# Attention with an expert layer: where the weighted-values product stands in the matmul queue

## The chip, the cores and the metric

One core of one Trainium2 chip runs the whole kernel. The metric is the device time of one execution in microseconds. The engines have short names in the profile: PE is TensorE (matmuls; PEld is its loading of stationary operands, which overlaps), DVE is VectorE, ACT is ScalarE, POOL is GpSimd, SP is SyncE, which issues most of the transfers.

## The reference, cut to what matters

Sixteen batch entries ("batches" below) of 100 query rows and 722 context rows, width 512, 16 heads of 32; then a mixture of 8 experts, two for each row.

```
xn  = layernorm(x)
Q   = xn @ Wq.T + bq          K = ctx @ Wk.T + bk          V = ctx @ Wv.T + bv
P   = softmax(Q K.T / sqrt(32))            per head
x1  = x + tanh(g_xattn) * ((P V) @ Wo.T + bo)
out = x1 + tanh(g_ffn) * top-2 mixture over 8 experts (gelu, 512 -> 2048 -> 512) of layernorm(x1)
```

## The kernel before, in words

**Stages.** The kernel has an attention stage that walks the 16 batches one after the other, and an expert stage behind it. The change touches the attention stage alone.

**Tiling.** Products that need more precision than one reduced pass split each operand in a high and a low half (`kh`, `kl`) and add three products. The context of a batch is padded to 732 = 6 tiles of 122 keys. The 16 heads of a batch go in four *groups* of four heads (`g` = 0 to 3; `G` counts groups over the whole kernel). For a group the kernel needs: the scores of 6 key tiles by 400 columns (4 heads by 100 queries), their exponentials in the buffer `prob`, the *weighted values* (`prob` times `vv`, `weigh_values`, L489, 24 small matmuls of a 122x32 stationary operand that leave 48 records), the *sums* of the exponentials (`sum_probs`, L499, 4 such matmuls of `acc`, 8 records), and a division of the one by the other (`normalise`, L834 and L835). The largest score of each head, to be subtracted before the exponential, is found from a separate product one group ahead (`max_heads` L447 on PE, `head_max` L828 on DVE, `diagonal` L693 on ACT), and is spread over the partitions by `broadcast_shift` (L457 on PE, copied by ACT at L676).

**The matmul queue.** PE's order is written out by hand in `iteration`. While it works on the attention of batch b it also computes the keys and values of batch b+1: each half of the context makes 4 key *units* (L364 to L366) and 3 value units (L372 to L374) of 4 *chunks* each, a chunk being three matmuls. The chunks are dealt over the stretches between the attention products by `SHARES`; a group has 16 chunks of keys (g = 0 and 2) or 12 of values (g = 1 and 3). The order in a group is:

```
scores of tiles 0-3 | sums of the group before | chunks 0 | scores of tiles 4-5 | a small product
| chunks 1 | first two maxima | a small product | chunks 2 | last two maxima | chunks 3
| weighted values of this group | chunks 4 | broadcast of the shift
```

The small products are the transposes of x (L410) and the output product `out_product` (L509, g = 0), `gate_transposes` (L516), the query product (L422) and the gate product (L523, g = 1), `positions` (L530) and the query transposes (L431, g = 2). All of them write the bank `pt`, so each waits until the one before it has been read; `out_product` waits so for the DVE's copy `xtl` (L853), and for the quotient `ot` of the last group of the batch before. In the last batch there are no chunks.

**The other engines.** DVE subtracts the shift from the scores in three pairs of tiles (`shifted`, L810), which also sets the banks of the scores free; ACT takes the exponentials (L682). `shifted` of group G writes `prob`, so it waits for `pv_read`, the end of the weighted values of G-1. `max_heads` waits until all three pairs of the group are shifted. Then DVE divides (`normalise`), reduces the maxima (`head_max`, which frees the banks for the next two heads), makes the low halves of the keys (`key_lo`, L820, which sets a projection bank free), and does the small steps of the gate (`choices` L901 to L903, `slots_of` L913 to L918 in g = 3, between the second and the third maximum). POOL adds the six tiles of exponentials up in three instructions (`sum_tiles`, L1081, L1082, L1083), subtracts for the low half of the context (L1087) and lays the queries out (L1073).

Of the kernel before, what the change touches and what calls it, by code (L numbers as in the profile page):

```python
# [63 lines left out]
T_EPI = ["op", "rT", "rm", "pos"]  # L64


SHARES = ((2, 3, 2, 5, 4), (2, 2, 0, 4, 4), (2, 3, 5, 2, 4), (2, 2, 4, 2, 2))


def t_index(b, kind, name):  # L70
# [65 lines left out]
def attention_phase(nc, A, sems):  # L136
# [6 lines left out]
    with ExitStack() as ctx:  # L143
# [235 lines left out]
        def tensor(pe):  # L379
# [80 lines left out]
            def scores(G, g, par, pairs):  # L460

                if 0 in pairs:
                    wait(pe, qb_ready, G + 1)
                for pair in pairs:
                    if pair == 2:
                        wait(pe, s_used, NT * G + NR)
                    else:
                        wait(pe, max_used, GH * (G + 1))
                    for u in range(2):
                        t = 2 * pair + u  # L470
                        for k, (kk, qq) in enumerate(((kh, qbh), (kh, qbl), (kl, qbh))):
                            for r in range(NR):
                                at = slice(r * RK, (r + 1) * RK)
                                last = pe.matmul(s_bank(pair, r)[:, u * RQ:(u + 1) * RQ],  # L474
                                                 kk[par][at, g, t * KT:(t + 1) * KT],
                                                 qq[g % 2][at, :, :].rearrange("p h q -> p (h q)"),
                                                 start=(k == 0), stop=(k == 2), tile_position=(r * RK, 0))
                                if u == 1 and k == 2:
                                    last.then_inc(s_ready, 1)

            def weigh_values(b, G, par, c):
                if c == 0:
                    wait(pe, v_copy, 2 * HT * (b + 1))

                wait(pe, norm_step, N_NORM * G)
                wait(pe, p_ready, NT * (G + 1))
                for t in range(NT):
                    for h in range(GH):
                        last = pe.matmul(po[h * DK:(h + 1) * DK, 0:LQ],  # L489
                                         vv[par][:, t, c * P + h * DK:c * P + (h + 1) * DK],  # L490
                                         prob[0:KT, t, h * LQ:(h + 1) * LQ], start=(t == 0), stop=(t == NT - 1),
                                         tile_position=(0, h * DK))
                last.then_inc(pv_read, 1)

            def sum_probs(G):

                wait(pe, sum_step, N_SUM * (G + 1))
                for h in range(GH):
                    last = pe.matmul(po[h * DK:(h + 1) * DK, P:P + LQ], ones[0:KT, 0:DK],  # L499
                                     acc[:, 0, h * LQ:(h + 1) * LQ], start=True, stop=True,  # L500
                                     tile_position=(0, h * DK))
                last.then_inc(pv_done, 1)
# [39 lines left out]
            def iteration(b, kind, par):  # L542
                more, prev = kind != "last", kind != "first"
                for g in range(NG):
                    G = NG * b + g
                    unit = pe_units(pe, b + 1, g // 2) if more else None
                    base = UK * (g % 2)

                    def next_max(j):
                        if g < NG - 1:  # L550
                            max_heads(G + 1, par, g + 1, j)
                        elif more:
                            max_heads(G + 1, 1 - par, 0, j, nxt=b + 1)

                    def project(stretch):
                        if more:
                            for at in range(sum(SHARES[g][:stretch]), sum(SHARES[g][:stretch + 1])):
                                unit(base + at // DC, (at % DC,))

                    scores(G, g, par, (0, 1))  # L560
                    if g or prev:
                        sum_probs(G - 1)
                    project(0)
                    scores(G, g, par, (2,))
                    if g == 0 and more:
                        x_transposes(b, kind, b + 1)
                    if g == 1 and prev:
                        gate_transposes(b, kind, b - 1)
                    if g == 2 and prev:
                        positions(b, kind, b - 1)  # L570
                    project(1)
                    next_max(0)
                    if g == 0:
                        if prev:
                            out_product(b, kind, b - 1)
                        else:
                            bias_product(b, kind)
                    if g == 1 and more:
                        q_product(b, kind, b + 1)
                    if g == 2 and more:  # L580
                        q_transposes(b, kind, b + 1)
                    project(2)
                    next_max(1)
                    if g == 1 and prev:
                        gate_product(b, kind, b - 1)
                    project(3)
                    weigh_values(b, G, par, g)
                    project(4)
                    if g < NG - 1 or more:
                        broadcast_shift(b, kind, f"bc{g}", G + 1)  # L590

# [25 lines left out]
                iteration(2 * i + 1, "mid", 1)  # L617
            iteration(B - 2, "mid", 0)
            iteration(B - 1, "last", 1)
            sum_probs(NG * B - 1)  # L620
            out_product(B, "epi", B - 1)
            gate_transposes(B, "epi", B - 1)
# [170 lines left out]
        def vector(dve):  # L793
# [37 lines left out]
            def normalise(G, c):  # L831
                dve.wait_ge(pv_done, G + 1)
                s = Chain(dve, norm_step, N_NORM * G)
                s.link(dve.reciprocal(rden[:, :], po[:, P:P + LQ]))  # L834
                s.then(dve.tensor_tensor(ot[:, c, :], po[:, 0:LQ], rden[:, :], ALU.mult))  # L835
# [96 lines left out]
            def iteration(b, kind, par):  # L932
                more, prev = kind != "last", kind != "first"
                skip = not more or isinstance(b, int) and b == B - 2
                for g in range(NG):
                    G = NG * b + g
                    keys = more and g % 2 == 0

                    def next_max(h):
                        if g < NG - 1:  # L940
                            head_max(G + 1, h, par)
                        elif more:
                            head_max(G + 1, h, 1 - par)

                    shifted(G, (0, 1))
                    shifted(G, (2,))
                    if g == 0 and more:
                        x_lo(b, kind, b + 1)
                    if g or prev:
                        normalise(G - 1, (g - 1) % NG)  # L950
                    if g == 2 and prev:
                        chosen = choices(b, kind, b - 1)
                    next_max(0)
                    next_max(1)
                    if keys:
                        key_lo(b + 1, g // 2, 0, 1 - par)
                    if g == 3 and prev:
                        slots_of(chosen, b - 1)
                    if g == 2 and more:
                        q_split(b, kind, b + 1)  # L960
                        key_lo(b + 1, g // 2, 1, 1 - par)
                    if g == 0 and not prev:
                        output_bias()
                    next_max(2)
                    if g == 0 and prev:
                        residual(b, kind, b - 1)
                    next_max(3)
                    if g == 0 and prev:
                        ln2_stats(b - 1)
                    if keys and g == 0:  # L970
                        key_lo(b + 1, g // 2, 1, 1 - par)
                    if keys:
                        key_lo(b + 1, g // 2, 2, 1 - par)
                    if g == 1 and prev:
                        gate(b, kind, b - 1)
                    if g == 2 and prev:
                        gate_weights(b - 1)
                        choose(chosen)
                    if g == 3 and not skip:
                        ln1_stats(b + 2)  # L980
                    if g == 3 and prev:
                        keep_choices(b - 1)
                    if keys:
                        key_lo(b + 1, g // 2, 3, 1 - par)
# [722 lines left out]
```

## Time and profile before

| what | us |
|---|---|
| three runs, median (lowest, highest) | 1923.46 (1921.63, 1925.79) |
| the profiled execution, its own time | 1920.14 |
| its span from first to last instruction | 1918.6 |
| attention of the 14 middle batches, from 131.94 to 1104.70 in the trace | 972.76 |
| PE busy in the span | 1742.0 (91%) |
| DVE, ACT, POOL busy in the span | 982.5, 856.0, 1059.2 |

PE is the engine that is busy nearly all of the time; the mean of its granted clock is 0.964 of full speed. Busy times of other engines tell little by themselves: what matters is for which of their results PE stands still. The timeline views give the start of each instruction and its length; "x48" is a run of 48 records merged into one line; what stands in brackets is idle time of that engine ahead of the instruction and who ended it.

### The profile page before, as it was taken

The numbers are of one execution on the slowest core, as the hardware profiler recorded it, in microseconds if no ns is written. First come the engines' busy times: TensorE is split into PE (matmuls) and PEld (weight loads), VectorE is DVE, ScalarE is ACT, GpSimd is POOL, SyncE is SP. The second block draws the span as 40 slices with busy tenths as digits, with TensorE's granted clock in tenths as the row PEclk, the third lists the DMA queues.
The fourth block names the chain that finished last, engine by engine and source line by source line (L and its number), as shares of the span: only waits on it lengthen the run. The fifth ranks groups of instructions, "written<-read, shape, count | busy, mean of one in ns | idle before, by whom it ended". The sixth has DMA issues, their size and how long they took to land.

```text
span 1918.6 us, 37631 instructions
## 1 busy us (share of the span) xinstructions
PE 1742.0 (91%) x13506; PEld 1408.8 (73%) x13507; DVE 982.5 (51%) x2157; ACT 856.0 (45%) x1485; POOL 1059.2 (55%) x787
## 2 busy tenths in 40 slices
PE   6999999999999999999999972999999999999990
PEld 5677667667777667767766751988999899898880
DVE  3555566566566566566656673234323342433425
ACT  3444445445555454444544450345344453544420
POOL 2354555554555465455455462567565585766764
PEclk9999999999999999999999985999999999999995
DMA  5221222223123123123122033345344364544545
GB/s 201 80 62 38 91 80 70 69 69 95 44 69 99 39 69 103 36 77 95 58 81 69 14 115 130 127 156 194 134 157 143 125 205 167 186 159 147 194 119 180
DMA packets 103422, 208.37 MB, mean 109 GB/s; under 512 B 11344, under 2 KB 62224, under 8 KB 102652
## 3 DMA queue, kind: packets, MB, share of 16 engines
q1 hardware_dynamic: 90364, 173.96, 28.1%
q0 software_dynamic: 10880, 28.34, 4.8%
q10 hardware_dynamic: 2048, 4.33, 0.7%
q8 instruction: 84, 1.38, 0.3%
q14 instruction: 46, 0.38, 0.1%
HBM read 149.03 MB, written 57.54 MB: 108 GB/s over the span
## 4 chain that ended last, share of the span: by engine, by line
PE 78%; DVE 9%; issue 6%; ACT 5%; DMA 2%; POOL 1%; DVEq 0%; POOLq 0%; ACTq 0%; SPq 0%
PE ph L1368 17%; PE py L1381 6%; PE py L1380 6%; PE py L1382 6%; PE pa L372 5%; PE psc L474 5%; PE pa L374 4%; PE pa L373 4%; PE pa L364 4%; PE pt L509 4%; PE po L489 3%; PE pa L365 3%; PE pa L366 3%; PE pt L422 2%; ACT prob L682 2%
## 5 line engine op out<-in xcount | busy, mean ns | idle before, releaser
L1530 POOL TENSOR_TENSOR wl<-wraw,wh 128x1024 fp32r<-128x1024 f32 x172 | 409.0, 2398 | 172.7 <-ACT wh L1410 168.2
L1465 DVE CAST hh<-ph 128x384 fp32r<-128x384 f32 x176 | 98.2, 558 | 406.5 <-ACT ph L1425 406.5
L1081 POOL TENSOR_TENSOR acc<-prob 122x800 f32<-122x800 f32 x64 | 121.8, 1902 | 305.9 <-ACT prob L682 304.5
L682 ACT ACTIVATE prob<-prob,mkey 122x400 f32<-122x400 f32 x384 | 217.2, 619 | 113.8 <-DVE prob L810 113.8
L1368 PE MATMUL ph<-xh,wh 128*128 128x384 f32 (+1 forms) x704 | 224.4, 319 | 10.9 <-issue 10.9
L1425 ACT ACTIVATE ph<-ph,b 128x384 f32<-128x384 f32 x176 | 97.6, 554 | 301.8 <-PE ph L1368 301.6
L810 DVE TENSOR_TENSOR prob<-psc,shift 122x400 f32<-122x400 f32 x256 | 134.9, 569 | 178.2 <-PE psc L474 177.8
L1368 PE MATMUL ph<-xh,wl 128*128 128x384 f32 (+1 forms) x704 | 224.1, 318 | 0.0
L1368 PE MATMUL ph<-xl,wh 128*128 128x384 f32 (+1 forms) x704 | 223.5, 317 | 0.0
L364 PE MATMUL pa<-ch,wkh 128*128 128x366 f32 x512 | 193.0, 377 | 32.6 <-DVE kl L820 19.1
L1380 PE MATMUL py<-wh,hh 128*128 128x512 f32 x464 | 183.4, 395 | 2.6 <-DVE hl L1467 2.6
L1381 PE MATMUL py<-wl,hh 128*128 128x512 f32 x464 | 182.9, 394 | 0.0
L1382 PE MATMUL py<-wh,hl 128*128 128x512 f32 x464 | 182.7, 394 | 0.0
L1410 ACT ACTIVATE wh<-wraw 128x1024 fp32r<-128x1024 f32 x172 | 178.6, 1050 | 0.0
L828 DVE CUSTOM_DVE_ANT_0 junk<-pm,mrow 100x732 bf16<-100x732 f32 x128 | 117.8, 920 | 117.1 <-PE psc L447 107.6
L365 PE MATMUL pa<-cl,wkh 128*128 128x366 f32 x512 | 171.2, 334 | 0.0
L366 PE MATMUL pa<-ch,wkl 128*128 128x366 f32 x512 | 170.5, 333 | 0.0
L372 PE MATMUL pa<-wvh,ch 128*122 128x512 f32 x384 | 164.8, 429 | 0.3 <-ACT vv L658 0.3
L653 ACT ACTIVATE kh<-pa,bk 128x366 fp32r<-128x366 f32 x128 | 71.7, 561 | 179.7 <-PE pa L366 179.7
L374 PE MATMUL pa<-wvl,ch 128*122 128x512 f32 x384 | 151.6, 395 | 0.0
L373 PE MATMUL pa<-wvh,cl 128*122 128x512 f32 x384 | 151.4, 394 | 0.0
L693 ACT ACTIVATE diag<-ident,mx 100x100 fp32r<-100x100 f32 x256 | 92.0, 375 | 132.7 <-DVE mx L828 132.6
(183 smaller groups left out, 3959.7 us busy)
## 6 DMA issues: line engine op xcount, KB each, us to landing
wraw<-in_W SPq DMA_DIRECT2D x176, 512.0 KB, 4.4
expert_slots<-zero SPq DMA_DIRECT2D x32, 1024.0 KB, 9.7
craw<-in_ctx SPq DMA_DIRECT2D x16, 732.0 KB, 5.5
craw<-in_ctx SPq DMA_DIRECT2D x16, 712.0 KB, 5.4
xr<-expert_slots SPq DMA_DIRECT2D x10, 768.0 KB
expert_slots<-y POOLq DMA_DIRECT2D x7, 768.0 KB, 4.0
xn<-in_x SPq DMA_DIRECT2D x16, 200.0 KB
x<-in_x SPq DMA_DIRECT2D x16, 200.0 KB
```

The costliest lines, as they stand in the source:

```text
L364: pe.matmul(o, wh, ch[half][:, c, :], start=(c == 0), stop=False)
L365: pe.matmul(o, wh, cl[half][:, c, :], start=False, stop=False)
L366: last = pe.matmul(o, wl, ch[half][:, c, :], start=False, stop=(c == DC - 1))
L372: pe.matmul(o, xh, wvh[:, c, :], start=(c == 0), stop=False)
L373: pe.matmul(o, xl, wvh[:, c, :], start=False, stop=False)
L374: last = pe.matmul(o, xh, wvl[:, c, :], start=False, stop=(c == DC - 1))
L682: act.activation(prob[0:KT, t, :], prob[0:KT, t, :], ACT.Exp, bias=mkey[:, bass.ds(NT * b + t, 1)], scale=SCALE).then_inc(p_ready, 1)
L1368: last = pe.matmul(ph[j % PH][:, 0:cols], w, x[:, c, 0:cols], start=(k == 0), stop=(k == 3 * DC - 1))
L1380: pe.matmul(py[:, s, :], h_h, wh[j % RING][:, 1, :], start=a, stop=False)
L1381: pe.matmul(py[:, s, :], h_h, wl[j % RING][:, 1, :], start=False, stop=False)
L1382: last = pe.matmul(py[:, s, :], h_l, wh[j % RING][:, 1, :], start=False, stop=b)
L1530: pool.tensor_tensor(wl[j % RING][:, :, :], wraw[(j // 2) % RAW][:, :, j % 2, :], f32(wh[j % RING][:, :, :]), ALU.subtract).then_inc(e_lo, 1)
```

## The change

`weigh_values` of group G-1 is issued in group G, behind the scores of tiles 0 to 3 and directly ahead of `sum_probs`, for the values of groups 0, 1 and 3 (those of group 3 go into group 0 of the next batch, those of the very last group behind the last iteration). Group 2 keeps its own `weigh_values` where it was, so it issues two. `SHARES` has four stretches for the groups that lost theirs; the sum of each stays 16 or 12. On DVE, `normalise` moves ahead of the third pair of `shifted`, and the second `key_lo` of group 0 moves ahead of the third and fourth maximum. No instruction is added or left out.

```
-SHARES = ((2, 3, 2, 5, 4), (2, 2, 0, 4, 4), (2, 3, 5, 2, 4), (2, 2, 4, 2, 2))
+SHARES = ((3, 5, 2, 6), (2, 4, 0, 6), (2, 3, 5, 2, 4), (2, 3, 3, 4))
...
                     scores(G, g, par, (0, 1))
+                    if g in (1, 2):
+                        weigh_values(b, G - 1, par, g - 1)
+                    elif g == 0 and prev:
+                        weigh_values(b - 1, G - 1, 1 - par, NG - 1)
                     if g or prev:
                         sum_probs(G - 1)
...
                     project(3)
-                    weigh_values(b, G, par, g)
-                    project(4)
+                    if g == 2:
+                        weigh_values(b, G, par, g)
+                        project(4)
                     if g < NG - 1 or more:
                         broadcast_shift(b, kind, f"bc{g}", G + 1)
...
             iteration(B - 1, "last", 1)
+            weigh_values(B - 1, NG * B - 1, 1, NG - 1)
             sum_probs(NG * B - 1)
...
                     shifted(G, (0, 1))
+                    if g or prev:
+                        normalise(G - 1, (g - 1) % NG)
                     shifted(G, (2,))
                     if g == 0 and more:
                         x_lo(b, kind, b + 1)
-                    if g or prev:
-                        normalise(G - 1, (g - 1) % NG)
...
                     if keys:
                         key_lo(b + 1, g // 2, 0, 1 - par)
+                    if g == 0 and more:
+                        key_lo(b + 1, g // 2, 1, 1 - par)
...
-                    if keys and g == 0:
-                        key_lo(b + 1, g // 2, 1, 1 - par)
```

## Rows read from the trace of the kernel before

**Rows 1.** The page's chain that ended last, by engine.
```profile
PE 78%; DVE 9%; issue 6%; ACT 5%; DMA 2%; POOL 1%; DVEq 0%; POOLq 0%; ACTq 0%; SPq 0%
```
**Rows 2.** Windows: length, busy time (instructions) of PE, PEld, DVE, ACT, POOL; clock, DMA, GB/s.
```profile
131.94:1104.70 972.76, 921.87 (x8625) 690.02 (x8624) 613.51 (x1468) 477.71 (x937) 514.58 (x486) 0.99 0.22 67
1104.70:1142.58 37.88, 27.66 (x328) 19.36 (x327) 25.48 (x62) 19.50 (x39) 26.69 (x25) 0.77 0.43 145
```
**Rows 3.** Waits of PE from 80 to 1080: total us, times, longest.
```profile
PE pt L509 <- DVE ot L835: 25.7, 14, 1.9
PE pa L364 <- DVE kl L820: 14.3, 28, 0.5
PE pt L422 <- ACT x2t L670: 6.8, 14, 0.5
```
**Rows 4.** Timeline of PE around weighted values between chunks (start, length, instruction, records).
```profile
514.20 0.39 PE L373 MATMUL pa<-wvh,cl 128*122 128x512 f32 x1
514.43 0.40 PE L374 MATMUL pa<-wvl,ch 128*122 128x512 f32 x1
514.75 1.24 PE L489 MATMUL po<-prob,vv 122*32 122x100 f32 x48
515.92 0.50 PE L372 MATMUL pa<-wvh,ch 128*122 128x512 f32 x1
```
**Rows 5.** Timeline of PE in a group 2: the sums, the next chunk, the first maxima.
```profile
520.55 0.38 PE L499 MATMUL po<-acc,ones 122*32 122x100 f32 x8
520.86 0.43 PE L364 MATMUL pa<-ch,wkh 128*128 128x366 f32 x1
...
524.94 0.41 PE L447 MATMUL pm<-kh,qbh 64*100 64x366 f32 x1
```
**Rows 6.** Timeline of DVE in the same group.
```profile
520.11 1.06 DVE L810 TENSOR_TENSOR prob<-psc,shift 122x400 f32<-122x400 f32 x2 [6.40 <-PE psc L474]
521.08 1.05 DVE L810 TENSOR_TENSOR prob<-pm,shift 122x400 f32<-122x400 f32 x2
...
523.96 0.78 DVE L834 RECIPROCAL rden<-po 128x100 f32<-128x100 f32 x1
...
524.95 0.15 DVE L901 TENSOR_TENSOR slot<-pt,seen 100x8 f32<-100x8 f32 x1
```
**Rows 7.** Timelines of a group 0: the output product on PE; `xtl` on DVE.
```profile
765.48 3.68 PE L509 MATMUL pt<-wo,ot 128*100 128x512 f32 x8 [1.86 <-DVE ot L835]
...
763.87 0.57 DVE L853 TENSOR_TENSOR xtl<-pt,xth 128x400 fp32r<-128x400 f32 x1 [1.69 <-ACT xth L662]
```
**Rows 8.** Timeline of a group 0 with a lower clock on PE, and one window of it.
```profile
626.01 5.37 PE L509 MATMUL pt<-wo,ot 128*100 128x512 f32 x8 [1.86 <-DVE ot L835]
...
628.00:630.00 2.00, 2.00 (x3) 0.65 (x3) 0.15 (x1) 0.05 (x1) 0.98 (x1) 0.50 0.00 0
```
**Rows 9.** Timeline of a group 3: DVE, the last diagonal on ACT, the broadcast on PE.
```profile
541.08 0.92 DVE L828 CUSTOM_DVE_ANT_0 junk<-pm,mrow 100x732 bf16<-100x732 f32 x1 [0.22 <-PE psc L447]
...
542.76 0.45 DVE L913 TENSOR_TENSOR skv<-sk,slot 100x64 f32<-100x64 f32 x1
...
543.51 1.64 DVE L917 TENSOR_SCALAR gone<-rankv,cum 100x8 f32<-100x8 f32 x1
...
547.38 0.38 ACT L693 ACTIVATE diag<-ident,mx 100x100 fp32r<-100x100 f32 x1 [0.46 <-DVE mx L828]
...
548.57 0.35 PE L457 MATMUL pt<-diag,onesr 100*128 100x400 f32 x1
```
**Rows 10.** Timeline of POOL in the same group 3: second and third addition.
```profile
543.22 1.91 POOL L1082 TENSOR_TENSOR acc<-acc,prob 122x800 f32<-122x800 f32 x1
545.20 1.08 POOL L1083 TENSOR_TENSOR acc<-acc 122x400 f32<-122x400 f32 x1
```
**Rows 11.** Timeline of another group 3: first addition on POOL, `skv` on DVE.
```profile
958.20 1.91 POOL L1081 TENSOR_TENSOR acc<-prob 122x800 f32<-122x800 f32 x1 [3.55 <-ACT prob L682]
959.46 0.74 DVE L913 TENSOR_TENSOR skv<-sk,slot 100x64 f32<-100x64 f32 x1
```

## The prediction

> **What bounds the kernel now.** I read the page's chain of waits first: 78% of it is PE [rows 1]. Then the windows by stretch: in the 14 middle batches PE is busy 921.87 of 972.76 us, in the last batch, which has no chunks, 27.66 of 37.88 up to its last broadcast [rows 2]. So in the middle batches a step of PE is worth its own length, the other engines count only where PE waits for them, and in the last batch the chain through DVE counts. Then PE's waits, which repeat in each middle batch [rows 3]: 1.87 us ahead of the output product in group 0, 0.5 for a key's low half in group 0 and again in group 2, 0.48 ahead of the query product in group 1. Last the timelines, for what a switch of shape costs and for what stands behind each wait. Times below are those of the trace, moved by what the change moves; W is `weigh_values`.
>
> **1. W next to the sums.** Chunk matmuls start 0.23 us apart (514.20, 514.43) [rows 4]. Behind the last one a next chunk would have started at 514.66, but W stands there and it starts at 515.92, and its first matmul takes 0.50 instead of 0.40: W costs PE 1.26 + 0.10 = 1.36. Start to start W takes 1.17, the sums 0.31 (520.55 to 520.86) [rows 4, 5], for 48 and 8 records: (1.17 - 0.31) / 40 = 0.0215 us a record. In front of the sums W adds its records alone, 48 x 0.0215 = 1.03, since the switches there are already paid by the sums. Saving 1.36 - 1.03 = 0.33 us each. Of 48 moved W, 45 stood between chunks (three in each of 15 batches): **-14.9 us**. The nearest other case would be that a run costs the same wherever it stands: 0 is the bound on that side.
>
> **2. What W now holds up.** DVE's first shift waits for W. In group 2 it started at 520.11 [rows 6]. Now W starts where the sums did, 520.55, and ends 1.24 later at 521.79; the shift starts at about 521.84, 1.73 late. Two pairs take 0.97 each (520.11 to 521.08), then comes the moved division, 0.99 (523.96 to 524.95), then the third pair, 1.06: all shifted at 525.8 to 525.9. PE's first maxima, which need this, come at 524.94 + 1.03 = 525.97 [rows 5]. Covered, by under 0.1 us. Groups 0 and 1 get three and two chunks more ahead of their first maxima (1.5 and 1.4 us), so there the cover is 1.4 us or more. Group 3 has no W in front and its third pair waits for PE's scores anyway, so the division fits. I take 0, bounds 0 and +4 us (0.3 us in each middle batch).
>
> **3. The output product.** It waits 14 times, 25.7 us in all, for the division [rows 3], which stood behind the third pair and behind `xtl`. The division now goes ahead of both. Late next is `xtl` itself, since its bank `pt` is the one that the product writes: it ended at 763.87 + 0.57 = 764.44 and waits for ACT, whose exponentials come 1.73 late with the shifts, so at 766.17. PE was there at 765.48 - 1.86 = 763.62 and comes 1.03 (W) and three key chunks (1.5) later, 766.15 [rows 7]. With the way of a semaphore 0.1 us is left: **-24.2 us**.
>
> **4. The two short waits.** The second key's low half in group 0 goes ahead of two maxima and the residual: half of the 28 waits go, **-7.0**; the other half, in group 2, move along with PE. In group 1 the query product now comes after two more chunks: its 0.48 goes, and a new 0.1 appears ahead of the gate transposes, because ACT's layer norm is 1.73 late: **-5.4** [rows 3].
>
> **5. The clock.** In 5 of the 14 middle batches PE's granted clock is at its lower level, 1.2 GHz instead of 2.4, behind the 1.86 us idle ahead of L509: clock 0.50 in that window, and the same product takes 5.37 instead of 3.68 [rows 7, 8]. Nine batches with the same idle show no drop. Without the idle these go: 5 x 1.69 = **-8.4**.
>
> **6. Group 3 loses its cover.** W and its stretch stood between the last maxima and the broadcast. Without it PE is at the broadcast at 548.57 - 1.36 = 547.21, and the last diagonal ended at 547.38 + 0.38 = 547.76 [rows 9]: 0.6 us of wait at least. But the third chunk ahead of the first maxima also makes these 0.70 late, and DVE was waiting for them (541.08, idle 0.22). So L913 comes at 543.46 instead of 542.76, and POOL's second addition runs from 543.22 to 545.13 [rows 9, 10]. Before, L913 met the first addition and took 0.45, to end at 543.21, just as L1082 began; in another batch, where the first addition was late and ended at 960.11, it took 0.74 and ended at 960.20 [rows 11]. Two lengths, one end: it waits for POOL's instruction. L917 does the same: 1.64 us, from 543.51 to 545.15, where L1082 ends at 545.13. So now L913 waits until 545.20 and L917, 0.30 behind it, meets L1083 (545.20, 1.08) and waits until about 546.3. Before, L917 ended at 545.15: 1.15 us late, and the third and fourth maximum with it. The last diagonal ends at 548.91, the broadcast at 548.95: PE waits 1.74 us, 14 times: **+24.4**.
> The other reading of these rows is that POOL only slows L913 by some share; then L917 still ends with L1082 and the wait is 0.6. The Trainium skill speaks for the first: in "SBUF — State Buffer", section "Who interferes with whom", a DVE instruction with two SBUF inputs and a GpSimd one that reads SBUF can't run together, and the later one "fully blocks". By that rule the sum comes out as below, by the other reading as in the first rival.
>
> **7. The clock again.** The new idle of 1.74 us is near the old one of 1.86, so I take the share of these, 5 of 14, at 1.69: **+8.4**. Bounds: none (-8.4) and all 14 (+15.2).
>
> **8. The last batch.** No chunks cover W there: in groups 0 to 2 the chain goes from shift over maxima to broadcast, and the first shift is 1.73 late and the third pair up to 2.7. Against that the old W in front of the broadcast goes, up to 1.36. Between 0.5 and 2.7 a group I take 1.7, as DVE's lateness is what lies on the chain: **+5**, bounds +1.5 and +8.
>
> **The sum:** -14.9 - 24.2 - 7.0 - 5.4 - 8.4 + 24.4 + 8.4 + 5 = **-22.1 us**. DMAs, SP's queue and POOL's order are not touched; POOL's additions end some 2.8 us later in groups 0 to 2, and the sums are read a whole group later. The expert stage is the same code. The profiled execution took 1920.14 (span 1918.6), so it gives 1898.0; its time lies 3.3 under the median of the runs shown, and against that median, 1923.46, the sum gives 1901.4.
>
> **The rivals.**
> - *L913 slips through*, in front of L1082 or beside it. PE then waits 0.6 in group 3 (8.4 in all instead of 24.4) and nothing drops the clock: -22.1 - 16.0 - 8.4 = -46.5, **1877 us**. For it: L913 misses POOL's gap by only 0.24 us. Against: the starts repeat from batch to batch within 0.05 us, and one batch in 14 had its additions 0.26 late.
> - *The join saves nothing*, the change doesn't do what it says: each run costs 1.36 wherever it stands. +14.9, **1916 us**. For it: nothing in the trace shows W behind scores. Against: the 0.0215 us a record.
> - *DVE becomes the bound: slower.* Place: W's end to the third shift in groups 0 to 2. If the cover of step 2 fails as in the last batch, 1.7 x 3 x 14 = +71, **1973 us**. It decides from 1.9 us of new wait a batch, where the 22.1 and 3.8 more are gone. Against: over 1.4 us of cover in two of the groups; for: under 0.1 in the third.
>
> **How the numbers follow.** Forecast 0.63, first rival 0.17, second 0.09, third 0.05, a mixture that ends near no change 0.06. The forecast's own range is 1888 to 1916 (the bounds of steps 2, 7 and 8, not all at once). The first rival lies below it and has to be in: 1874 to 1916. A measurement tells about 0.2%, 3.8 us, from no change: faster 0.91, within that 0.04, slower 0.05. The predicted time is 1901.
>
> **What would show it.** In PE's waits: L509 at 0.1 to 0.2 us each (or gone) and for `xtl`; L422 for `x2t` gone; 14 waits for `kl` instead of 28; a new one, L457 for the diagonal, 14 times 1.7. Runs of 48 L489 records directly behind L474, with L499 at their end. L913 at some 1.7 us and L917 at 0.8. Wrong it would be if L457 waits 0.6 (first rival), if L489 still adds 1.36 (second), or if L447 waits for `prob` in groups 0 to 2 (third).

## The result, and the profile after

The changed kernel took 1909.41 us (median), against 1923.38 for the kernel before: ratio 0.9926, 95% interval 0.991 to 0.9943. It is some 14 us faster. One of its four executions took 4066.0 us, in the slow state, and counts in that median but not in the ratio; the other three took 1907.51, 1907.69 and 1911.13. The forecast was 22.1 us faster, 1901, with a range from 1874 to 1916. The profiled execution took 1911.13, with a span of 1909.6 instead of 1918.6, and is the longest of these three, so its stretches sum to 9.0 and not to 14.

The windows by stretch (length, busy us and count of PE, PEld, DVE, ACT, POOL, granted clock, DMA share, GB/s), to be read against [rows 2]:
```profile
128.72:1083.00 954.28, 915.29 (x8625) 701.11 (x8624) 617.53 (x1469) 475.40 (x938) 515.21 (x488) 0.99 0.23 69
1083.00:1133.58 50.58, 35.84 (x375) 26.06 (x376) 25.31 (x62) 19.66 (x39) 26.62 (x25) 0.60 0.29 101
```
The 14 middle batches went from 972.76 to 954.28, 18.5 us less. The last batch up to its last broadcast went from 37.88 to 50.58, 12.7 more. The first batch is 2.7 shorter, the start 0.5, and from the last broadcast to the end both kernels take 776.0.

PE's waits between 80 and 1080 (total us, times, longest), against [rows 3]:
```profile
PE pt L457 <- ACT diag L699: 19.8, 13, 1.6
PE pa L364 <- DVE kl L826: 7.4, 15, 0.5
PE pt L523 <- ACT qs L672: 3.8, 14, 0.3
PE pt L509 <- DVE xtl L859: 2.6, 13, 0.2
```
The output product's 25.7 us have become 2.6 and are owed to `xtl`; half of the waits for `kl` are gone; the query product's wait is gone; and a new one stands first, the broadcast of group 3 waiting for the last diagonal.

From one broadcast to the next (worked out from the starts of L457 in each trace; "clean" is without a drop of the clock), the four groups of a middle batch took:

| us | group 0 | group 1 | group 2 | group 3 | sum |
|---|---|---|---|---|---|
| before, clean | 20.20 | 18.91 | 15.46 | 14.30 | 68.87 |
| forecast for after | 17.64 | 18.19 | 16.49 | 14.68 | 67.00 |
| after, clean | 17.92 | 18.34 | 16.46 | 14.66 | 67.38 |

The forecast row is not printed in the prediction; it is the old length of each group with the terms of steps 1 to 6 that fall into it. After, seven of the 14 group 0 are longer, 19.1 to 19.5, by a lower clock.

**W next to the sums.** PE's timeline in a group 2 of the changed kernel:
```profile
234.05 0.27 PE L474 MATMUL pm<-qbh,kl 64*122 64x200 f32 x2
234.25 1.24 PE L489 MATMUL po<-prob,vv 122*32 122x100 f32 x48
235.30 0.35 PE L499 MATMUL po<-acc,ones 122*32 122x100 f32 x8
235.59 0.43 PE L364 MATMUL pa<-ch,wkh 128*128 128x366 f32 x1
```
From the start of W to the start of the sums it is 1.05 us, where W between two chunks cost 1.36 [rows 4]. The sums start 1.25 us behind the start of the last score, and before 0.20 behind it: W adds 1.05, and no change of shape of its own.

**Group 3.** PE, DVE, ACT and POOL in one group 3, the answer to [rows 9, 10]:
```profile
190.55 1.90 POOL L1088 TENSOR_TENSOR acc<-acc,prob 122x800 f32<-122x800 f32 x1
190.80 1.73 DVE L919 TENSOR_TENSOR skv<-sk,slot 100x64 f32<-100x64 f32 x1
...
192.53 1.05 POOL L1089 TENSOR_TENSOR acc<-acc 122x400 f32<-122x400 f32 x1
192.82 0.79 DVE L923 TENSOR_SCALAR gone<-rankv,cum 100x8 f32<-100x8 f32 x1
...
195.84 0.38 ACT L699 ACTIVATE diag<-ident,mx 100x100 fp32r<-100x100 f32 x1 [0.46 <-DVE mx L834]
196.27 0.45 PE L457 MATMUL pt<-diag,onesr 100*128 100x400 f32 x1 [1.58 <-ACT diag L699]
```
L919 (L913 before) starts 0.25 us after POOL's second addition and takes 1.73 us for 100x64 elements: it ends at 192.53, just behind that addition, which ends at 192.45. L923 then meets the third addition and ends with it. In 13 of the 14 middle batches L919 takes 1.73 to 1.77 in this place. The fourteenth did the same work with POOL's second addition 0.26 late, and there L919 came in just ahead of the addition:
```profile
941.33 0.22 DVE L919 TENSOR_TENSOR skv<-sk,slot 100x64 f32<-100x64 f32 x1
941.39 1.94 POOL L1088 TENSOR_TENSOR acc<-acc,prob 122x800 f32<-122x800 f32 x1
...
941.84 1.51 DVE L923 TENSOR_SCALAR gone<-rankv,cum 100x8 f32<-100x8 f32 x1
...
946.01 0.45 PE L457 MATMUL pt<-diag,onesr 100*128 100x400 f32 x1 [0.80 <-ACT diag L699]
```
That group is 0.82 us shorter, 13.84 against 14.66, for a quarter of a microsecond in the start of one instruction: the first rival of the prediction, once in 14.

### The profile page after: what moved, and what is told of

The parts are those of the page before. It is cut to its first block, busy times and chain, and to the rows that moved or that the text cites. A ratio compares the mean times of both kernels' runs of the same rounds, so it can differ in the third digit from the quotient of the medians.

```text
span 1909.6 us, 37631 instructions
## 1 busy us (share of the span) xinstructions
PE 1743.4 (91%) x13506; PEld 1427.8 (75%) x13507; DVE 983.4 (51%) x2157; ACT 853.9 (45%) x1485; POOL 1060.3 (56%) x787
## 4 chain that ended last, share of the span: by engine, by line
PE 77%; DVE 8%; issue 7%; ACT 5%; DMA 2%; POOL 1%; DVEq 0%; POOLq 0%; ACTq 0%; SPq 0%
PE ph L1374 17%; PE py L1387 6%; PE py L1386 6%; PE py L1388 6%; PE psc L474 5%; PE po L489 4%; PE pa L364 4%; PE pa L372 3%; PE pt L509 3%; PE pa L365 3%; PE pa L366 3%; PE pa L374 3%; PE pa L373 3%; PE pm L474 2%; PE pt L422 2%
## 5 line engine op out<-in xcount | busy, mean ns | idle before, releaser
L1374 PE MATMUL ph<-xh,wh 128*128 128x384 f32 (+1 forms) x704 | 224.6, 319 | 12.4 <-issue 12.4
L1374 PEld LDWEIGHTS ph<-xh,wh 128*128 128x128 f32 x704 | 133.8, 190 | 21.3 <-issue 14.5
```

The source lines that it names most:

```text
L1374: last = pe.matmul(ph[j % PH][:, 0:cols], w, x[:, c, 0:cols], start=(k == 0), stop=(k == 3 * DC - 1))
```

## The experiments

Each is an edit of the changed kernel, unless it says otherwise, and its ratio is to the kernel before, on the same chip; the medians of before were 1922.74 (e2 to e5), 1921.02 (e1, e6, e7, e10) and 1920.78 (e8, e9). A difference between the times of two experiments of different groups carries the 1 to 2 us by which these differ.

**e1: the vector part alone.** The kernel before with the two moves on DVE; PE's order and the shares as before.
```
 shifted(G, (0, 1))
+if g or prev: normalise(G - 1, (g - 1) % NG)
 shifted(G, (2,))
 if g == 0 and more: x_lo(b, kind, b + 1)
-if g or prev: normalise(G - 1, (g - 1) % NG)
...
 if keys: key_lo(b + 1, g // 2, 0, 1 - par)
+if g == 0 and more: key_lo(b + 1, g // 2, 1, 1 - par)
...
-if keys and g == 0: key_lo(b + 1, g // 2, 1, 1 - par)
```


> The kernel before with the two moves on DVE alone (the division ahead of the third pair, the second key_lo of group 0 ahead of two maxima); PE's order and the shares as before. Theory (the wait of the output product was DVE's order; behind the division stands xtl, which W does not delay here): L509 waits 0.95 instead of 1.86 us, 12.7 us less; half of the kl waits go, 7 us less; the drops of the clock behind L509 become fewer, 0 to 8.4 us less: 1899 us, between 1893 and 1904. Rival (these waits only went because the chunks ahead of them came in): no gain, 1920 or more.

1893.31 us, ratio 0.9862 (0.9844 to 0.988), at the lower edge of the expected range. PE's waits between 140 and 1000:
```profile
PE pt L509 <- DVE xtl L853: 11.6, 12, 1.0
PE pa L364 <- DVE kl L820: 6.5, 13, 0.5
PE pt L422 <- ACT x2t L670: 6.3, 13, 0.5
```
L509 waits 0.97 and for `xtl`, as expected. The groups take 18.76, 18.91, 15.43 and 14.29, sum 67.39, and in none of the 14 middle batches is one longer: no drop of the clock, so all 8.4 us of these go. The result that matters: **these two moves alone give 28 us, the whole change 14**. The sum of a clean middle batch is the same with and without the move of W, 67.39 and 67.38. The move of W brought nothing there on balance, and it cost the seven drops (10.6 us) and a last batch of 50.58 us where e1's takes 41.64. The experiments that follow take the balance apart.

**e2: `slots_of` behind the maxima.** In group 3 DVE does the gate's small steps after the fourth maximum, not between the second and the third.
```
-if g == 3 and prev: slots_of(chosen, b - 1)
...
 next_max(3)
+if g == 3 and prev: slots_of(chosen, b - 1)
```


> The changed kernel (1909.4 us, 1911.1 in its profile) with slots_of in group 3 moved behind the fourth maximum on DVE, nothing else. Theory (what is left of the gain is lost at the broadcast of group 3, where the last diagonal is late because L919 and L923 wait for POOL's additions between the second and the third maximum): the 1.6 us wait of L457 goes in all middle batches, 19.8 us, and with it the clock drops that follow it (7 batches at 1.5 us): 1880 us, between 1876 and 1890. Rival (the stretch ahead of the broadcast is too short by itself, whatever DVE does in between): the third maximum comes at most 0.4 us earlier and the wait stays above 1 us: 1903 or more.

1874.67 us, ratio 0.9746 (0.9727 to 0.9764), below what was expected. The end of a group 3:
```profile
259.01 0.22 DVE L919 TENSOR_TENSOR skv<-sk,slot 100x64 f32<-100x64 f32 x1
...
259.52 0.23 DVE L923 TENSOR_SCALAR gone<-rankv,cum 100x8 f32<-100x8 f32 x1
...
259.95 0.35 PE L457 MATMUL pt<-diag,onesr 100*128 100x400 f32 x1
```
The same instructions now take 0.22 and 0.23, as POOL has just ended its third addition, and L457 doesn't wait. Group 3 takes 12.91 in all 14 batches, 1.75 less, and no group 0 is longer than 17.90: the seven drops are gone with the idle time. The middle batches are 36.5 us shorter (14 x 1.75 and seven drops of 1.5 make 35 of them), the last batch is 4.3 shorter (46.27 instead of 50.58), and what stands around them 1.3 longer: the 39.5 between the two profiled spans (1909.6 and 1870.1). Between the times of the runs it is 33 to 35.

**e3: one chunk moved back.** `slots_of` stays; the chunk that delayed the maxima of group 3 goes behind them.
```
-SHARES = ((3, 5, 2, 6), (2, 4, 0, 6), (2, 3, 5, 2, 4), (2, 3, 3, 4))
+SHARES = ((3, 5, 2, 6), (2, 4, 0, 6), (2, 3, 5, 2, 4), (2, 2, 3, 5))
```


> The changed kernel with SHARES of group 3 as (2, 2, 3, 5): one chunk goes from ahead of the first maxima to behind the last ones, so the maxima are as early as in the kernel before. Theory (the exclusive port): L919 then meets POOL's first addition instead of the second, takes 0.45 us, L923 ends with the second addition, and the broadcast waits 0.6 instead of 1.6 us: 14 us less, and fewer clock drops, 1890 us, between 1884 and 1897. Rival (POOL has no part; only the order of PE counts): maxima and PE's arrival move together by one chunk, 0.7 us earlier and 0 later, so the wait shrinks by 0.7 at most, 1900 us; or L919 still takes 1.7 us.

1884.65 us, ratio 0.9801 (0.978 to 0.9822), within the expected range.
```profile
255.38 0.46 DVE L919 TENSOR_TENSOR skv<-sk,slot 100x64 f32<-100x64 f32 x1
...
256.13 1.64 DVE L923 TENSOR_SCALAR gone<-rankv,cum 100x8 f32<-100x8 f32 x1
...
260.43 0.45 PE L457 MATMUL pt<-diag,onesr 100*128 100x400 f32 x1 [0.44 <-ACT diag L699]
```
L919 is back at 0.46 and L923 at 1.64, their old times [rows 9]. The wait is 0.44 instead of 1.58, more than the 0.7 that the chunk itself moves: POOL's additions are part of it. No drops here either. Two of the four numbers in one tuple were worth 23 to 25 us of this kernel.

**e4: the last batch as before.** W stays in its own group where there are no chunks.
```
-if g in (1, 2):
+if g in (1, 2) and more:
     weigh_values(b, G - 1, par, g - 1)
-elif g == 0 and prev:
+elif g == 0 and prev and more:
...
-if g == 2:
+if g == 2 or not more or (b == B - 2 and g == 3):
     weigh_values(b, G, par, g)
...
-weigh_values(B - 1, NG * B - 1, 1, NG - 1)
```


> The changed kernel with the weighted values of the last batch (and of group 3 of the one before it) back in their old place; the middle batches as changed. Theory (without chunks the moved product lies on DVE's chain, at half clock): the last batch's three broadcasts take 38 to 40 us again instead of 50.6, 11 to 12 us less: 1898 us, between 1895 and 1902. Rival (the last batch is longer because PE's clock fell there by chance of the phase, not by the order): no change, 1909, with the last batch still near 50 us.

1900.53 us, ratio 0.9881 (0.9862 to 0.9899), as expected. The last batch, same columns as above:
```profile
1083.49:1123.59 40.10, 29.32 (x327) 20.07 (x327) 25.47 (x60) 19.66 (x39) 26.37 (x25) 0.74 0.36 128
```
40.10 us instead of 50.58. Why it was so long shows in the changed kernel's group 0 of that batch, PE and DVE:
```profile
1086.22 2.23 PE L489 MATMUL po<-prob,vv 122*32 122x100 f32 x48
...
1088.67 1.06 DVE L816 TENSOR_TENSOR prob<-psc,shift 122x400 f32<-122x400 f32 x2 [5.60 <-PE po L489]
```
At the lower clock the scores and W take about twice their time (W 2.23 instead of 1.24), and here they stand on the chain: the first shift starts 5.2 us after the first score (1083.50). Before it was 1.02 (1104.98 to 1106.00), and with the prediction's 1.73 it would have been 2.75. In e2 PE has the same order in this group and ran at full clock: there it is 2.94, and the group takes 15.06 us instead of 19.46 (windows of group 0 of the last batch, e2 first, then the changed kernel; the clock is third from the end):
```profile
1046.39:1061.45 15.06, 8.72 (x110) 5.04 (x108) 10.19 (x26) 5.84 (x12) 8.28 (x8) 1.00 0.87 300
1083.00:1102.46 19.46, 13.98 (x109) 8.71 (x110) 8.66 (x19) 5.79 (x12) 7.97 (x7) 0.65 0.61 220
```
So the low clock in this group is some 4 of the 12.7 us by which the last batch had grown.

**e5: the sums apart from W.** The sums go behind the first stretch of chunks.
```
-if g or prev: sum_probs(G - 1)
 project(0)
+if g or prev: sum_probs(G - 1)
```


> The changed kernel with the sums behind the first stretch of chunks, the weighted values left where they are: the run of 56 records is two runs of 48 and 8 again. Theory (each run of another shape costs PE 0.3 us at its ends, and joining them is what saved 0.33 us each): 45 to 48 times 0.3 more, 13 to 16 us: 1923 us, between 1919 and 1928. Rival (the switches cost nothing, the saving is only in the waits): no change, 1909 within 3.

1912.21 us, ratio 0.9932 (0.991 to 0.9954): 3 us more by the medians, 1 by the ratios, which can't be told from nothing, and not 15. The expectation was wrong and the time is where the rival had it, but the rival is not shown by it: I had counted two more changes of shape a group and there is one (scores, W, chunks, sums, scores instead of scores, W and sums, chunks, scores). Group 2 is 0.14 longer, group 3 0.21; groups 0 and 1 are unchanged. A miscounted experiment, repeated as e9.

**e9: the sums between two chunks,** on e2, where little waiting is left that could hide it.
```
+if more: unit(base, (0,))
 if g or prev: sum_probs(G - 1)
-project(0)
+if more:
+    for at in range(1, SHARES[g][0]): unit(base + at // DC, (at % DC,))
```


> The kernel with slots_of behind the maxima (1874.7 us, no long wait left that could hide it), with the sums put behind the first chunk of the first stretch: weighted values, one chunk, sums, the other chunks. e5 had added one change of shape a group, not two as its expectation took; this one adds two in groups 0 to 2 and one in group 3. Theory (each change of shape costs PE 0.16 us): group 2 is 0.33 longer, group 3 0.17, groups 0 and 1 between 0.15 and 0.33, where PE stood 0.15 for ACT before the transposes: 12 us more, 1887 us, between 1882 and 1891. Rival (shape changes cost nothing): 1875 within 3, and group 2 stays at 16.45.

1882.93 us, ratio 0.9807 (0.9793 to 0.982), within the expected range: 8.3 more than e2, and 9.5 more in the middle batches of the traces (927.26 against 917.75).
```profile
236.43 0.33 PE L366 MATMUL pa<-ch,wkl 128*128 128x366 f32 x1
236.68 0.38 PE L499 MATMUL po<-acc,ones 122*32 122x100 f32 x8
236.99 0.44 PE L364 MATMUL pa<-ch,wkh 128*128 128x366 f32 x1
```
Group 2 is 0.33 longer in every batch (16.46 to 16.79), group 3 0.2 (12.91 to 13.11), group 1 0.14, group 0 nothing. Group 2 has two more changes of shape and group 3 one, so a change costs 0.16 to 0.2 us where PE is the bound. In groups 0 and 1 it disappears in waits that were there before: in the changed kernel and in e2 the transposes behind the last scores start 0.37 and 0.39 after them, in e9 0.20, as the next product does elsewhere, and the 0.2 at L509 in group 0 is gone too.

**e6: the division late.** Back behind the third pair and `xtl`.
```
-if g or prev: normalise(G - 1, (g - 1) % NG)
 shifted(G, (2,))
 if g == 0 and more: x_lo(b, kind, b + 1)
+if g or prev: normalise(G - 1, (g - 1) % NG)
```


> The changed kernel with the division back behind the third pair and xtl. Theory: the quotient ends about 0.9 us behind xtl, so L509 waits 1.1 instead of 0.2 us, 12 to 13 us more; the clock can go either way by 5: 1922 us, between 1916 and 1928. Rival (three more chunks ahead of the output product cover the division wherever it stands): no change, 1909 within 3.

1911.34 us, ratio 0.9948 (0.993 to 0.9966). The time is under the expected range and where the rival had it, yet the wait is the expected one; L509 waits for `ot` again:
```profile
PE pt L509 <- DVE ot L841: 13.6, 14, 1.0
```
A clean group 0 is 18.72 instead of 17.92, so 14 x 0.8 = 11 us are lost, a little less than expected. But only one group 0 of the middle batches had a drop of the clock, where the changed kernel had seven. That gave 9 back, so the time hardly moved: a case where the total alone would have said that the division's place doesn't matter.

**e7: the key's low half late.** The second `key_lo` of group 0 back behind the statistics.
```
-if g == 0 and more: key_lo(b + 1, g // 2, 1, 1 - par)
...
+if keys and g == 0: key_lo(b + 1, g // 2, 1, 1 - par)
 if keys: key_lo(b + 1, g // 2, 2, 1 - par)
```


> The changed kernel with the second key_lo of group 0 back behind the fourth maximum and the layer norm's statistics. Theory (the new shares start the fourth key unit in the stretch behind the last maxima, so its bank must be free earlier): PE waits about 3 us for kl in each of 15 batches, 43 to 46 us more, and behind so long an idle the clock drops more often, up to 11 us: 1960 us, between 1948 and 1972. Rival (PE would wait at the broadcast anyway, so the wait only moves): under 10 us more.

1975.92 us, ratio 1.0286 (1.0268 to 1.0304), a bit over the expected range. The wait is the expected one:
```profile
223.65 0.43 PE L364 MATMUL pa<-ch,wkh 128*128 128x366 f32 x1 [3.17 <-DVE kl L826]
```
Group 0 takes 22.0 to 24.2. The new shares need this move on DVE; in the kernel before the same order cost 0.5 us.

**e8: e2 and e4 together.**

> The changed kernel with slots_of behind the fourth maximum and the last batch in the old order; shares as changed. Against the vector part alone (1893.3 us) this is the move of the weighted values with its two side costs taken off. Theory: per middle batch 65.5 us instead of 67.4, the last batch 40: 1866 us, between 1862 and 1870. Rival (the two costs overlap, so that taking off the second gives nothing once the first is gone): 1874.

1868.16 us, ratio 0.9722 (0.9709 to 0.9735), within the expected range. The groups are those of e2, the last batch takes 40.7. The second cost comes off on top of the first.

**e10: e8 with other shares in group 2.**
```
-(2, 3, 5, 2, 4)
+(2, 3, 3, 4, 4)
```


> The changed kernel with slots_of behind the fourth maximum, the last batch in the old order, and SHARES of group 2 as (2, 3, 3, 4, 4) so that the third key unit starts behind the last maxima, when its bank is free. Theory: slots_of alone gave 1874.7; the last batch takes 40 instead of 46 us, 7 to 8 us less; of the 0.49 us wait for kl in group 2 0.1 us is left, as the second pair of maxima then comes when the first is just read, 5 us less: 1862 us, between 1858 and 1868. Rival (the wait for kl becomes one of the same length ahead of the second maxima): 1867.

1857.85 us, ratio 0.9673 (0.9657 to 0.9689): 10 us less than e8, where 5 were expected of the shares, a shade under the expected range, and the fastest version of this study. PE's waits between 80 and 1040, and, as a window with the columns of the first fence, the middle batches:
```profile
PE pt L523 <- ACT qs L672: 3.8, 14, 0.3
PE pt L509 <- DVE xtl L859: 2.9, 14, 0.2
```
```profile
127.54:1036.74 909.20, 899.18 (x8673) 692.25 (x8671) 588.85 (x1466) 478.03 (x938) 515.79 (x488) 1.00 0.24 72
```
The wait for `kl` is gone and group 2 is 0.70 us shorter (16.46 to 15.76), though the profile had listed the wait at 0.49. PE is now busy 899 of 909 us of the middle batches.

## Why the prediction was right, and where its sizes were off

The sign and the range held, and the likeliest case, with PE waiting at the broadcast of group 3 for DVE behind POOL, is what happened. The signs that it named were found. The lower end of its own range, 1888, lies 1.5 under what the bounds of its steps give together (1889.5); nothing hangs on it. By its steps:

- **Step 1, the join (-14.9):** right. 0.31 us each by the timeline (1.05 against 1.36), and e9 gives 0.16 for a change of shape, two of which a W between chunks needs. The second rival (no saving) falls by both.
- **Step 2, the cover (0):** right. In group 2 the third pair ended at about 239.6 in the trace, and the maxima stood on PE at 239.68; no wait of L447 for `prob` in groups 0 to 2 of the middle batches. The third rival fell there; it is true of the last batch, where there are no chunks (e4).
- **Step 3, the output product (-24.2):** the mechanism right, `xtl` late next by 0.2 instead of 0.1. e1 has DVE's order alone, and L509 still waits 0.97 there: 0.89 of the 1.86 us, 12.5 of the 24.2, was that order, and the rest W and the chunks that came in ahead.
- **Step 4, the short waits (-12.4):** both went. Of the new ones I had named 0.1 ahead of the gate transposes; there were 0.17 in group 0 and 0.19 in group 1 (0.37 and 0.39 behind the last score instead of 0.20). That, with 0.1 more at L509 and 0.1 at the first scores behind the broadcast's wait, is the 0.4 us by which a clean batch is longer than forecast (67.38 against 67.00): 14 x 0.38 = 5.3 us.
- **Step 6, group 3 (+24.4):** right in place, cause and size. Group 3 is 1.75 us longer than without the wait (14.66 against 12.91 in e2), forecast 1.74. By the Trainium skill's "SBUF — State Buffer", section "Who interferes with whom", L919 would be blocked until POOL's addition ends; the traces agree: 1.73 us beside it, 0.22 ahead of it (batch at 941) and 0.22 without it (e2), for the same instruction.
- **Steps 5 and 7, the clock (-8.4, +8.4):** right that the drops go with the idle time and come back with the new one. The share was a guess: 7 batches instead of 5, all of them among the 12 whose group 0 follows a wait of 1.6, some 1.5 us each, 10.6 instead of 8.4.
- **Step 8, the last batch (+5):** the term that was mis-sized. With the 1.03 us of the one W that comes in there it was some 6, and measured 12.7. I added delays at full speed, while the row of that batch showed a clock of 0.77 [rows 2]; after it was 0.60, and the scores and W that now stand on the chain take twice their time. That is not all of it: in e2, with group 0 at full clock, the last batch is still 8.4 longer than before (46.27 against 37.88), so the 1.7 us a group were too few as well; its group 0 is 2.4 longer.

The difference of some 13 us to the profiled execution is then: last batch 6.7, small waits 5.3, clock 2.2, and 1.0 for a group 3 in which L924 too met a POOL instruction, less 0.8 for the short group 3 and 1.5 to 2 in the first batch. What the prediction didn't ask is what each half of the change is worth by itself. It booked -24.2 and -7.0 to the change as a whole. By e1 the vector half earns 12.5 of the 24.2, all of the 7.0 and all of the clock's 8.4, and the move of W nets nothing in a clean middle batch: 1.0 saved by the joins, 0.8 at the output product and 0.5 ahead of the query product go into 1.75 at the broadcast and the small waits. Between e1 and e8, which has the move, `slots_of` out of the way and the old last batch, lie 25 us, about what the 1.86 us between their clean batches (67.39 and 65.53) make in 14. `slots_of` late without the move was not run, but PE has no wait of L457 in the middle batches of e1 that it could take away. So the move of W is worth some 25 us once its two side costs are off. W's move without the two moves on DVE was not run either; e7, with one of them missing, is slower than the kernel before.

## What to carry to other kernels

A product that fills the time between two steps of a chain is cover as well as work: before it is moved, look at what ends behind it, and size that wait with everything that shifts along, as one chunk of 0.7 us made the wait 1.58 here instead of 0.44 (e3), by way of another engine's instruction. Split a change by engine and time the halves; two moves on VectorE were worth 28 us and the whole change 14, until the side costs of the other half were found. At the end of a loop, where the filling work is missing, keep the order that the chain wants.

## What the runs showed of the hardware that I had not expected

- A wait of PE costs more than the profile lists. The 0.49 us for `kl` cost 0.70 (e10), and the 1.58 at L457 cost 1.75 (e2): 0.17 to 0.2 us more, both behind a chunk. The idle time counts from the modelled end of the last matmul, while without a wait the next one starts ahead of that end (0.23 us behind the start of a matmul that takes 0.40 [rows 4]). Behind W it is less: there the next one starts 1.17 behind the start of a run of 1.24 [rows 4], and the wait of 0.48 for `kl` in group 0 cost 0.55 (group 0 is 1.44 shorter in e1, 0.89 of it at L509).
- The clock falls to its lower level behind idle times of quite different worth. Behind 1.58 us at the broadcast it fell in 7 of 12 batches, in e4 and e5 (1.58 and 1.8 us) in 6 of 12; in e6, with the same wait and one of 1.0 us more in group 0, in 1 of 12; behind 1.86 us in the kernel before in 5 of 14; behind 0.44 (e3) and 0.97 alone (e1) in none. In the changed kernel it stood at half from about 400.5 to 403.9 behind the broadcast at 399.83:
```profile
402.00:404.00 2.00, 2.00 (x44) 1.82 (x46) 0.00 (x0) 0.00 (x0) 1.78 (x3) 0.52 0.00 0
```
What decides between 1 and 7 of 12 stays open; no run here tells it apart.
